# Combining the expert results of a small audio model: the third addition of every tile moves from GpSimd to VectorE

## The chip, the cores and the metric

The kernel runs on one core of a Trainium2 chip. The metric is the device time of one execution in microseconds (us). Kernels are compared by the median of several executions.

## What is computed

Eight sequences of 375 frames with 128 features pass through three blocks. A convolution over 5 frames leaves 371 rows of 256 values per sequence. Causal attention with 16 heads follows, and then a mixture of 16 experts, of which every row uses 4, beside one shared expert. Each block's result is added to its input. The end of the reference is what the change concerns:

```
top_w, top_idx = jax.lax.top_k(probs, TOP_K)
top_w = top_w / jnp.sum(top_w, axis=-1, keepdims=True)
...
moe_out = jnp.einsum('ted,te->td', eout, combine)
shared = jax.nn.silu(xf @ sw1.T) * (xf @ sw3.T) @ sw2.T
return (moe_out + shared).reshape(bsz, seq_len, dim)
...
h = h + _L0_ffn_ref(_layernorm(h, axis=-1), ...)
```

So a row of the output is the sum of five rows of 256 values: four weighted expert results and the residual row, which by then holds the shared expert's part as well.

## The kernel before

A sequence's 371 rows are three tiles (`NT`) of 128, 128 and 115 rows, so there are `B * NT` = 24 tiles. Convolution and attention of the eight sequences run as a software pipeline. Routing then sorts the rows by expert. The expert slots follow: TensorE multiplies tiles of gathered rows by an expert's weights, VectorE scales the products (line 1417), and GpSimd scatters them by indirect DMA (line 1604) to `results` in HBM. There the four results of one row lie side by side, 4 KB together.

The last stage begins when the last scatter has landed. It has four parties:

- SyncE loads `results` tile by tile into `yc` (line 499): 128 partitions with 4 KB each. `yc` has `GATHERED` = 8 places. The load of tile n waits until the first addition of tile n-8 has read its place.
- VectorE makes the first two additions, by the function `pairs` (line 1452: four rows into two, 512 values per partition, into `pair_sum`, 2 places) and the function `choices` (line 1459: two into one, 256 values, into `choice_sum`, `SUMMED` = 6 places). The loop at line 1462 issues `pairs(n)` and then `choices(n-1)`. Before `pairs(n)` it waits for `choices(n-2)`, which is the instruction just ahead.
- GpSimd makes the third addition (line 1618: `choice_sum` plus the tile of `resid` into `total`, 256 values, 6 places). It waits for the store of tile n-6, which read the place.
- ScalarE's queue stores `total` to the output (lines 1066 and 1068; the 115-row tiles in two parts, of 112 and 3 rows). It computes nothing in this stage.

```
for n in range(B * NT):
    if n >= GATHERED:
        sp.wait_ge(pair_ready, n - GATHERED + 1)
    load(n)
...
for n in range(B * NT):
    b, t = n // NT, n % NT
    act.wait_ge(total_ready, n + 1)
    row, even = T * b + 128 * t, ROWS[t] // 16 * 16
    act.dma_start(out_d[row:row + even], total[0:even, n % SUMMED, :]).then_inc(out_sent[n % SUMMED], 16)
```

The functions that the change touches:

Of the kernel before, what the change touches and what calls it, by code (L numbers as in the profile page):

```python
# [8 lines left out]
B, T_IN, FEAT = 8, 375, 128  # L9
CONTEXT = 5  # L10
T = T_IN - (CONTEXT - 1)
D = 256
KC = D // 128
NT = -(-T // 128)
TP = NT * 128
ROWS = [min(128, T - 128 * t) for t in range(NT)]
# [49 lines left out]
GATHERED, SUMMED = 8, 6  # L66
# [9 lines left out]
ALU = mybir.AluOpType  # L76
# [52 lines left out]
def build(nc, xT_d, convw_d, vec_d, cols_d, qkb_d, wqkv_d, wo_d, gate_d, w13_d, w2_d, out_d):  # L129
    with ExitStack() as ctx:  # L130
        def sb(name, shape, dt=F32):
            return ctx.enter_context(nc.sbuf_tensor(name, shape, dt))
# [4 lines left out]
        def sem(name):  # L137
            return ctx.enter_context(nc.semaphore(name))
# [28 lines left out]
        resid = sb("resid", [128, B * NT, D])  # L167
# [96 lines left out]
        total = sb("total", [128, SUMMED, D])  # L264
        yc = sb("yc", [128, GATHERED, TOPK, D])
        pair_sum = sb("pair_sum", [128, 2, 2, D])
        choice_sum = sb("choice_sum", [128, SUMMED, D])

        work, ex, mx, pv = ps("work"), ps("ex"), ps("mx"), ps("pv")

# [38 lines left out]
        pair_ready, choice_ready, total_ready = sem("pair_ready"), sem("choice_ready"), sem("total_ready")  # L309
        out_sent = [sem(f"out_sent{i}") for i in range(SUMMED)]  # L310
# [14 lines left out]
        def out_parts(n):  # L325

            return sum(16 * (2 if ROWS[m % NT] % 16 else 1) for m in range(n % SUMMED, n, SUMMED))
# [745 lines left out]
        def _(dve):  # L1073
# [354 lines left out]
            for j in range(TIGHT, SLOTS):  # L1428
                slot(j)
                n = j - LAST_ROUTE  # L1430
# [18 lines left out]
            def pairs(n):  # L1449
                r, i = ROWS[n % NT], n % GATHERED  # L1450
                dve.wait_ge(yc_in[i], 16 * (n // GATHERED + 1))
                nc.vector.tensor_tensor(pair_sum[0:r, n % 2], yc[0:r, i, 0:2], yc[0:r, i, 2:4], ALU.add).then_inc(pair_ready, 1)

            def choices(n):
                r = ROWS[n % NT]
                dve.wait_ge(pair_ready, n + 1)
                if n >= SUMMED:
                    dve.wait_ge(total_ready, n - SUMMED + 1)
                nc.vector.tensor_tensor(choice_sum[0:r, n % SUMMED, :], pair_sum[0:r, n % 2, 0], pair_sum[0:r, n % 2, 1],
                                        ALU.add).then_inc(choice_ready, 1)  # L1460

            for n in range(B * NT):
                if n >= 2:
                    dve.wait_ge(choice_ready, n - 1)
                pairs(n)
                if n:
                    choices(n - 1)
            choices(B * NT - 1)


        @block.gpsimd
        def _(pool):
# [137 lines left out]
                if j >= SENDS_AT and (j - SENDS_AT) % 2 == 0 and (j - SENDS_AT) // 2 < NT * TOPK:  # L1610
                    send(n2s[1], (j - SENDS_AT) // 2, late_sent)

            for n in range(B * NT):
                r = ROWS[n % NT]
                pool.wait_ge(choice_ready, n + 1)
                if n >= SUMMED:
                    pool.wait_ge(out_sent[n % SUMMED], out_parts(n))
                nc.gpsimd.tensor_tensor(total[0:r, n % SUMMED, :], choice_sum[0:r, n % SUMMED, :], resid[0:r, n, :],  # L1618
                                        ALU.add).then_inc(total_ready, 1)


# [32 lines left out]
```

## Time and profile before

| | |
|---|---|
| median of 3 executions | 715.1 us (714.01 to 715.34) |
| the profiled execution | 712.47 us |
| its span, first to last instruction | 710.7 us |
| busy in the span: TensorE, VectorE, ScalarE, GpSimd | 83%, 68%, 47%, 58% |
| the last stage, from the first load's issue to the end of the span | 661.75 to 710.7 us |

Times within the span are counted from its start. Durations, waits and start times of the rows come from that one execution. "Idle before" an instruction is the time that its engine had nothing to do, and the name behind the arrow is what ended it. A DMA row's last number is the time from issue to landing. The shares of the whole span say little on this change, since TensorE has no work in the last stage; that stage is read by itself.

### The profile page before, as it was taken

Reading aid. Unit: us, or ns where it says so; the run is one execution under the profiler, and the core shown is the slowest. Engines: PE = TensorE matmul, PEld = TensorE weight load, DVE = VectorE, ACT = ScalarE, POOL = GpSimd, SP = SyncE. Lnnn points to the kernel's source line nnn. Section 1 sums busy time; section 2 is a strip of 40 time slices with the busy share of each in tenths; the row PEclk is TensorE's granted clock in tenths of the full one; section 3 lists DMA queues with packets and bytes.
Section 4 is the critical chain, followed back from the end, with each engine's and each line's share of the span. In section 5 each row is a group of like instructions: output and inputs, shape, how many; then the busy total and the mean of one; then the engine's idle time right before and its main releaser. Section 6 shows DMA issues by size and latency. Waiting matters only on the chain.

```text
span 710.7 us, 14796 instructions
## 1 busy us (share of the span) xinstructions
PE 590.7 (83%) x4416; PEld 441.9 (62%) x4416; DVE 483.1 (68%) x1712; ACT 335.0 (47%) x837; POOL 414.1 (58%) x643
## 2 busy tenths in 40 slices
PE   5957999998999989889889779998999999999000
PEld 4633655755656656557545458787889999998000
DVE  3456775786776867867867555476766777777495
ACT  1301454463463453543646255457566777776000
POOL 5330354534875956848938365546677666666474
PEclk9867999999999999999999999999999999999555
DMA  5263505717348156265189423335596555552795
GB/s 167 71 145 78 132 13 134 194 46 165 93 106 179 58 123 155 63 144 131 54 173 336 140 92 87 113 93 180 178 299 180 168 162 147 171 169 67 271 412 197
DMA packets 65503, 104.54 MB, mean 147 GB/s; under 512 B 13544, under 2 KB 52407, under 8 KB 65041
## 3 DMA queue, kind: packets, MB, share of 16 engines
q1 hardware_dynamic: 48673, 73.96, 39.0%
q0 software_dynamic: 11840, 24.98, 10.2%
q10 hardware_dynamic: 4912, 4.65, 2.0%
q8 instruction: 37, 0.61, 0.4%
q14 instruction: 41, 0.34, 0.2%
HBM read 60.21 MB, written 44.95 MB: 148 GB/s over the span
## 4 chain that ended last, share of the span: by engine, by line
PE 42%; POOL 14%; DVE 13%; issue 5%; ACT 3%; DMA 1%; ACTq 0%; SPq 0%; POOLq 0%; DVEq 0%
PE ex L838 13%; PE pv L846 7%; PE work L818 4%; POOL expert_rows L1520 4%; PE pv L615 4%; POOL total L1618 3%; PE mx L838 3%; PE work L651 2%; POOL P L1531 2%; DVE nmax L1176 2%; POOL rstd L1553 1%; DVE nmax L1179 1%; POOL hcur L1540 1%; PE work L631 1%; POOL resid L1548 1%
## 5 line engine op out<-in xcount | busy, mean ns | idle before, releaser
L1604 POOL DMA_INDIRECT results<-scaled,place_i x108 | 105.4, 976 | 59.9 <-issue 41.7
L1520 POOL DMA_INDIRECT expert_rows<-n,row_i x96 | 101.8, 1060 | 20.5 <-issue 18.7
L838 PE MATMUL ex<-rowsT,w_now 128*128 128x128 f32 x816 | 108.7, 276 | 3.0 <-ACT rowsT L1021 1.2
L838 PEld LDWEIGHTS ex<-rowsT,w_now 128*128 128x128 f32 x816 | 99.2, 192 | 5.8 <-issue 4.1
L1531 POOL TENSOR_SCALAR_AFFINE_SELECT P<-P 128x256 f32<-128x256 f32 x128 | 52.8, 412 | 63.0 <-ACT P L899 61.7
L1176 DVE TENSOR_REDUCE nmax<-mx 128x1 f32<-128x371 f32 x128 | 68.8, 538 | 21.2 <-PE mx L585 20.4
L846 PE MATMUL pv<-w,hidden 128*128 (+1 forms) x264 | 79.8, 384 | 2.4 <-DVE scaled L1417 1.5
L1021 ACT ACTIVATE rowsT<-work 128x256 f32<-128x256 f32 x132 | 50.6, 384 | 48.0 <-PE work L818 47.5
L897 ACT ACTIVATE P<-ex 128x371 f32<-128x371 f32 x128 | 60.8, 475 | 26.1 <-PE ex L600 24.5
L1038 ACT ACTIVATE w_now<-w 128x512 f32 x108 | 67.4, 624 | 7.2 <-PE ex L838 5.3
L1384 DVE TENSOR_TENSOR hidden<-silu,ex 128x128 f32<-128x128 f32 x108 | 31.1, 288 | 44.7 <-ACT silu L1050 44.6
L1553 POOL TENSOR_TENSOR rstd<-mv,neg_half 128x1 f32<-128x1 f32 (+1 forms) x48 | 27.9, 581 | 57.6 <-DVE mv L1250 55.8
L899 ACT ACTIVATE P<-ex 128x371 f32<-128x371 f32 x128 | 61.1, 478 | 0.0
L631 PE MATMUL work<-convw,xT 128*128 128x256 f32 (+1 forms) x240 | 59.3, 399 | 0.0
L651 PE MATMUL work<-n1T,wqk 128*128 128x371 f32 x128 | 50.8, 526 | 3.4 <-DVE r L1210 2.8
L1179 DVE TENSOR_REDUCE nmax<-mx 128x1 f32<-128x256 f32 x128 | 53.0, 414 | 0.0
L1559 POOL TENSOR_TENSOR qkp<-r,qkp 128x371 bf16<-128x371 f32 x32 | 27.3, 867 | 42.8 <-ACT qkp L923 42.6
L1417 DVE TENSOR_SCALAR scaled<-pv,factor 128x256 f32<-128x256 f32 x108 | 51.7, 478 | 0.5 <-PE pv L846 0.5
L818 PE MATMUL work<-ident,rows 128*128 128x128 f32 x264 | 51.7, 278 | 0.0
L631 PEld LDWEIGHTS work<-convw,xT 128*128 128x128 f32 (+1 forms) x240 | 46.2, 199 | 7.1
L615 PE MATMUL pv<-P,V 128*32 128x371 f32 (+2 forms) x768 | 47.3, 379 | 3.0 <-POOL P L1534 3.0
L584 PE MATMUL mx<-mask_bf,ident_bf 128*128 128x115 bf16 x128 | 28.3, 221 | 21.7 <-DVE nmax L1176 16.2
(210 smaller groups left out, 1330.4 us busy)
## 6 DMA issues: line engine op xcount, KB each, us to landing
rows<-expert_rows SPq DMA_DIRECT2D x108, 134.5 KB, 2.2
yc<-results SPq DMA_DIRECT2D x24, 512.0 KB, 10.9
qk_scratch<-qkp SPq DMA_DIRECT2D x16, 576.0 KB, 3.9
Qs<-qk_scratch SPq DMA_DIRECT2D x96, 96.0 KB, 3.2
w<-w_in SPq DMA_DIRECT2D x3, 2176.0 KB
Ks<-qk_scratch SPq DMA_DIRECT2D x16, 288.0 KB, 5.0
Ks<-qk_scratch SPq DMA_DIRECT2D x16, 192.0 KB, 5.4
expert_rows<-n SPq DMA_DIRECT2D x24, 128.0 KB, 4.4
```

What stands on the lines that cost most here:

```text
L615: mm = pe.matmul(pv[32 * j:32 * j + VW, values_bank(s, g), q0:T], V[p][:, kt, h, :], probs, start=(kt == 0), stop=(kt == NT - 1))
L631: mm = pe.matmul(w[0:ROWS[t], 0:D], xT[:, 128 * t + c:128 * t + c + ROWS[t]], convw[:, c, :], start=(c == 0), stop=(c == CONTEXT - 1))
L651: mm = pe.matmul(w[:, 0:T], wqk[:, c, qk, 128 * half:128 * (half + 1)], n1T[:, c, 0:T], start=(c == 0), stop=(c == KC - 1))
L818: mm = pe.transpose(rowT_place(j)[:, 128 * c:128 * (c + 1)], rows[:, u, 128 * c:128 * (c + 1)], ident[:])
L838: mm = pe.matmul(hid_place(j)[:, units], w, rowsT[:, j % 2, 128 * c:128 * (c + 1)], start=(c == 0), stop=(c == KC - 1))
L846: pe.matmul(y_place(j), hidden[:, j % 2, :], w2[:, bass.ds(expert[n], 1), :].rearrange("p a d -> p (a d)") if kind == "expert" else w2[:, ...
L899: nc.scalar.activation(P[:, h % 8, 1, :], ex[:, 1, 0:T], ACT.Exp).then_inc(exp_done, 1)
L1038: nc.scalar.activation(w13_now[:, n % 2], w13[:, :, bass.ds(expert[n], 1), :].rearrange("p c a h -> p c (a h)"), ACT.Copy).then_inc(w13_co ...
L1176: nc.vector.tensor_reduce(nmax[:, 2, h:h + 1], mx[:, 0, 0:T], AX.X, ALU.max, negate=True).then_inc(mxa_done, 1)
L1520: nc.gpsimd.indirect_dma_start(out=expert_rows, out_offset=bass.IndirectOffsetOnAxis(ap=row_i[0:ROWS[t], n:n + 1], axis=0), in_=n2[0:ROWS[ ...
L1531: nc.gpsimd.affine_select(out=blocks, in_=blocks, pattern=[[0, 2], [1, 128]], compare_op=ALU.is_ge, fill=0.0, base=0, channel_multiplier=-1)
L1604: nc.gpsimd.indirect_dma_start(out=results, out_offset=bass.IndirectOffsetOnAxis(ap=place_i[:, u:u + 1], axis=0), in_=scaled[:, u, :], in_ ...
```

## The change

All three additions of a tile are VectorE's. A new function `totals` makes the third one; GpSimd's loop is gone. The new loop issues `pairs(n)`, `choices(n-1)`, `totals(n-2)`. `choice_sum` has 3 places in place of 6. The wait for the store of tile n-6 stands in `totals`, on VectorE.

```diff
-        choice_sum = sb("choice_sum", [128, SUMMED, D])
+        choice_sum = sb("choice_sum", [128, 3, D])
...
             def pairs(n):
                 r, i = ROWS[n % NT], n % GATHERED
                 dve.wait_ge(yc_in[i], 16 * (n // GATHERED + 1))
+                if n >= 2:
+                    dve.wait_ge(choice_ready, n - 1)
                 nc.vector.tensor_tensor(pair_sum[0:r, n % 2], yc[0:r, i, 0:2], yc[0:r, i, 2:4], ALU.add).then_inc(pair_ready, 1)
 
             def choices(n):
                 r = ROWS[n % NT]
                 dve.wait_ge(pair_ready, n + 1)
+                if n >= 3:
+                    dve.wait_ge(total_ready, n - 2)
+                nc.vector.tensor_tensor(choice_sum[0:r, n % 3, :], pair_sum[0:r, n % 2, 0], pair_sum[0:r, n % 2, 1],
+                                        ALU.add).then_inc(choice_ready, 1)
+
+            def totals(n):
+                r = ROWS[n % NT]
+                dve.wait_ge(choice_ready, n + 1)
                 if n >= SUMMED:
-                    dve.wait_ge(total_ready, n - SUMMED + 1)
-                nc.vector.tensor_tensor(choice_sum[0:r, n % SUMMED, :], pair_sum[0:r, n % 2, 0], pair_sum[0:r, n % 2, 1],
-                                        ALU.add).then_inc(choice_ready, 1)
-
-            for n in range(B * NT):
+                    dve.wait_ge(out_sent[n % SUMMED], out_parts(n))
+                nc.vector.tensor_tensor(total[0:r, n % SUMMED, :], choice_sum[0:r, n % 3, :], resid[0:r, n, :],
+                                        ALU.add).then_inc(total_ready, 1)
+
+            for n in range(B * NT + 2):
+                if n < B * NT:
+                    pairs(n)
+                if 1 <= n <= B * NT:
+                    choices(n - 1)
                 if n >= 2:
-                    dve.wait_ge(choice_ready, n - 1)
-                pairs(n)
-                if n:
-                    choices(n - 1)
-            choices(B * NT - 1)
+                    totals(n - 2)
...
-            for n in range(B * NT):
-                r = ROWS[n % NT]
-                pool.wait_ge(choice_ready, n + 1)
-                if n >= SUMMED:
-                    pool.wait_ge(out_sent[n % SUMMED], out_parts(n))
-                nc.gpsimd.tensor_tensor(total[0:r, n % SUMMED, :], choice_sum[0:r, n % SUMMED, :], resid[0:r, n, :],
-                                        ALU.add).then_inc(total_ready, 1)
```

VectorE's order in the steady part of the last stage, before; `yc_in` tells that a load has landed, the other names tell which addition is done:

```order
L1459 TENSOR_TENSOR choice_sum<-pair_sum 128x256 [waits total_ready,pair_ready]
L1452 TENSOR_TENSOR pair_sum<-yc 115x512 [waits yc_in1,choice_ready]
L1459 TENSOR_TENSOR choice_sum<-pair_sum 128x256 [waits total_ready,pair_ready]
L1452 TENSOR_TENSOR pair_sum<-yc 128x512 [waits yc_in2,choice_ready]
L1459 TENSOR_TENSOR choice_sum<-pair_sum 115x256 [waits total_ready,pair_ready]
```

VectorE at the same place with the change; `out_sent` tells that a store has landed:

```order
L1461 TENSOR_TENSOR choice_sum<-pair_sum 128x256 [waits total_ready,pair_ready]
L1469 TENSOR_TENSOR total<-choice_sum,resid 115x256 [waits out_sent2,choice_ready]
L1454 TENSOR_TENSOR pair_sum<-yc 115x512 [waits choice_ready,yc_in1]
L1461 TENSOR_TENSOR choice_sum<-pair_sum 128x256 [waits total_ready,pair_ready]
L1469 TENSOR_TENSOR total<-choice_sum,resid 128x256 [waits out_sent3,choice_ready]
L1454 TENSOR_TENSOR pair_sum<-yc 128x512 [waits choice_ready,yc_in2]
L1461 TENSOR_TENSOR choice_sum<-pair_sum 115x256 [waits total_ready,pair_ready]
```

Between a `choices` and the next `pairs` there is now a `totals`, with a wait for a store.

The end of VectorE's program, before:

```order
L1452 TENSOR_TENSOR pair_sum<-yc 115x512 [waits yc_in7,choice_ready]
L1459 TENSOR_TENSOR choice_sum<-pair_sum 128x256 [waits total_ready,pair_ready]
L1459 TENSOR_TENSOR choice_sum<-pair_sum 115x256 [waits total_ready,pair_ready]
L130 UNCONDITIONAL_BRANCH
```

The end of VectorE's program with the change:

```order
L1454 TENSOR_TENSOR pair_sum<-yc 115x512 [waits choice_ready,yc_in7]
L1461 TENSOR_TENSOR choice_sum<-pair_sum 128x256 [waits total_ready,pair_ready]
L1469 TENSOR_TENSOR total<-choice_sum,resid 128x256 [waits out_sent3,choice_ready]
L1461 TENSOR_TENSOR choice_sum<-pair_sum 115x256 [waits total_ready,pair_ready]
L1469 TENSOR_TENSOR total<-choice_sum,resid 128x256 [waits out_sent4,choice_ready]
L1469 TENSOR_TENSOR total<-choice_sum,resid 115x256 [waits out_sent5,choice_ready]
L130 UNCONDITIONAL_BRANCH
```

After the last `pairs` five additions follow on VectorE where there were two there and two on GpSimd. The orders of the other engines are as before, apart from GpSimd's 24 additions, which are gone.

## Rows read from the trace of the kernel before

**Rows 1.** The chain that ended last: start, us, what; its end.
```profile
659.49 2.07 DMA results<-scaled,place_i
663.07 6.35 DMA yc<-results
669.52 1.13 DVE pair_sum L1452
674.24 1.23 POOL total L1618
...
701.25 1.23 POOL total L1618
```

**Rows 2.** Timeline of the last stage, steady part: start, us, engine, line, operation.
```profile
677.37 0.69 DVE L1452 TENSOR_TENSOR pair_sum<-yc 115x512 f32<-115x512 f32 x1
677.42 1.23 POOL L1618 TENSOR_TENSOR total<-choice_sum,resid 128x256 f32<-128x256 f32 x1 [0.36 <-DVE choice_sum L1459]
677.98 0.94 DVE L1459 TENSOR_TENSOR choice_sum<-pair_sum 128x256 f32<-128x256 f32 x1
678.96 0.69 DVE L1452 TENSOR_TENSOR pair_sum<-yc 128x512 f32<-128x512 f32 x1
```

**Rows 3.** Timeline of the stage's beginning, where GpSimd is mostly idle.
```profile
667.06 0.42 DVE L1459 TENSOR_TENSOR choice_sum<-pair_sum 128x256 f32<-128x256 f32 x1
667.56 0.72 POOL L1618 TENSOR_TENSOR total<-choice_sum,resid 128x256 f32<-128x256 f32 x1 [7.10 <-DVE choice_sum L1459]
668.28 0.69 DVE L1452 TENSOR_TENSOR pair_sum<-yc 115x512 f32<-115x512 f32 x1 [0.80 <-DMA yc<-results]
668.31 4.36 ACTq L1066 DMA_DIRECT2D out<-total  x3
668.89 0.42 DVE L1459 TENSOR_TENSOR choice_sum<-pair_sum 128x256 f32<-128x256 f32 x1
...
670.58 0.41 DVE L1459 TENSOR_TENSOR choice_sum<-pair_sum 115x256 f32<-115x256 f32 x1
671.02 0.69 DVE L1452 TENSOR_TENSOR pair_sum<-yc 128x512 f32<-128x512 f32 x1
```

**Rows 4.** DMA issues, last us to landing: loads at 661.7, 665.8, 689.2; stores 668.3, 692.9.
```profile
yc<-results SPq DMA_DIRECT2D x1, 512.0 KB, 3.4
yc<-results SPq DMA_DIRECT2D x1, 512.0 KB, 10.7
yc<-results SPq DMA_DIRECT2D x1, 512.0 KB, 10.9
out<-total ACTq DMA_DIRECT2D x1, 128.0 KB, 5.8
out<-total ACTq DMA_DIRECT2D x1, 128.0 KB, 6.3
```

**Rows 5.** Windows: length, busy PE, PEld, DVE, ACT, POOL, clock, DMA share, GB/s.
```profile
667.00:668.00 1.00, 0.00 (x0) 0.00 (x0) 0.48 (x2) 0.00 (x0) 0.44 (x1) 0.50 1.02 414
668.00:669.00 1.00, 0.00 (x0) 0.00 (x0) 0.72 (x2) 0.00 (x0) 0.28 (x1) 0.50 1.05 430
670.00:698.00 28.00, 0.00 (x0) 0.00 (x0) 27.41 (x36) 0.00 (x0) 20.97 (x18) 0.50 1.04 411
703.00:704.00 1.00, 0.00 (x0) 0.00 (x0) 0.09 (x1) 0.00 (x0) 1.00 (x2) 0.50 0.39 131
```

**Rows 6.** Timeline of the stage's end.
```profile
701.21 0.69 DVE L1452 TENSOR_TENSOR pair_sum<-yc 115x512 f32<-115x512 f32 x1
701.81 1.28 DVE L1459 TENSOR_TENSOR choice_sum<-pair_sum 128x256 f32<-128x256 f32 x2
702.84 1.51 POOL L1618 TENSOR_TENSOR total<-choice_sum,resid 128x256 f32<-128x256 f32 x2 [0.36 <-DVE choice_sum L1459]
704.75 0.33 ACTq L1068 DMA_DIRECT2D out<-total  x1
```

**Rows 7.** DMA issues of 655 to 711 us: count, KB each, median us to landing.
```profile
out<-total ACTq DMA_DIRECT2D x16, 128.0 KB, 5.7
out<-total ACTq DMA_DIRECT2D x8, 112.0 KB
out<-total ACTq DMA_DIRECT2D x8, 3.0 KB
```

## The prediction

> **What bounds the kernel now.** I read the chain of waits first, then the timeline of the last stage, then its DMA. The reader is to see in the chain [rows 1] that from 674 us on every step is the third addition on GpSimd, one after the other, up to the last. The step between two of them is the same all the way: (701.25 - 674.24) / 17 = 1.589 us a tile. The timeline shows what sets it [rows 2]: VectorE's first addition takes 0.69 us, its second 0.94, and the next first addition starts 1.59 after the one before, with no wait between. So VectorE is full and GpSimd is not (0.36 us idle per tile).
>
> VectorE is full only because the two engines hold each other up. With GpSimd idle the second addition takes 0.42 us in place of 0.94; GpSimd's takes 0.72 where it runs nearly alone and 1.23 beside VectorE [rows 2, 3]. So 0.52 us of VectorE's 1.59 is lost to its neighbour.
>
> The third view is the DMA, and it decides. A load that finds an empty queue lands 3.4 us after its issue. In the steady part a load takes 10.7 to 10.9 us [rows 4], so it spends most of that behind others: 10.9 / 1.59 is about 7 loads under way, of 8 places. The 16 engines' packets fill 1.04 of the time, at 411 GB/s, over the whole of 670 to 698 us [rows 5]. A queue that always holds seven loads runs as fast as it can, so its pace can be read from landings. Load 8 is issued at about 665.8 and lands at 665.8 + 10.7 = 676.5; load 23, the last, at 689.2 + 10.9 = 700.1 [rows 4]. That is 23.6 / 15 = **1.573 us a tile, 1% less than VectorE's 1.589**. VectorE is the bound, the DMA is right behind it, and it has run ahead by little: the last load lands at 700.1 and its first addition starts at 701.21 [rows 6], a slack of 1.1 us.
>
> **The change, part by part.**
>
> GpSimd's 24 additions and their waits go, and with them the mutual delay. VectorE gets 24 more additions of 256 values. I price one by the nearest row, VectorE's second addition without GpSimd: 0.42 us [rows 3].
>
> What VectorE needs per tile is bounded from both sides. A first addition is followed by a second 0.61 us after its start (668.28 to 668.89), so 0.08 of its 0.69 is overlapped; if the short ones overlap as much, each takes 0.34, and the tile 0.61 + 2 x 0.34 = 1.29 us. A short one whose successor waits for its result is followed after 0.44 (670.58 to 671.02) [rows 3]; with that for both, and 0.69 + 0.03 for the first, the tile takes 1.60. The upper end doesn't apply, since in the new order no addition waits for the one just ahead of it, except the very last: `pairs(n)` waits for `choices(n-2)`, `totals(n-2)` for `choices(n-2)`, both one round back. I take 1.3 to 1.5, below 1.573. So **the DMA becomes the bound in the steady part, at 1.573 us**, and VectorE waits for loads.
>
> The steady part then gives only the slack: the last load lands when it did, 700.1, and its first addition starts at once. That is 1.1 us.
>
> Does the landing itself move? Loads and stores share the engines. The loads alone went at 414 GB/s (667 to 668 us, ahead of the first store) [rows 3, 5], 524 kB / 414 = 1.27 us a tile, so a tile's store costs the loads 1.573 - 1.27 = 0.30 us. The first store starts later than before: `totals(0)` stands behind `choices(1)` of 668.89, so it ends near 669.7, where the store began at 668.31 [rows 3]; 1.4 us, or 0.9 store less in the loads' way, 0.27 earlier. Later VectorE runs up to 1.1 us ahead of its old times, 0.7 store more, 0.2 later. I take nothing and keep 0.3 both ways.
>
> The end after the last landing gets shorter. Before, from the start of the last first addition to the end of the last total: 701.21 to 702.84 + 1.51 = 704.35, 3.14 us [rows 6]. Now five short additions follow the first: 0.61 + 4 x 0.34 + 0.42 = 2.39, or with 0.44 for each step 2.79. I take 2.5, so 0.6 us less (0.35 to 0.75). The stores behind it, issue of the last at 704.75, are ScalarE's as before and move along.
>
> The other edits: `choice_sum` with 3 places delays nobody, as its reader is now the same engine one round later. The wait for the store of tile n-6 stands ahead of the next `pairs` on VectorE, and behind that `pairs` wait SyncE's loads. A store lands 5.8 to 6.3 us after its issue [rows 4]. Six tiles at 1.573 are 9.4 us; less 0.42 for the addition and 0.03 to the issue (667.56 + 0.72 = 668.28, store at 668.31 [rows 3]) leaves 9.0. The wait is over by some 2.7 us before it is reached, so it costs nothing; that slack is its cover. SyncE's order and GpSimd's queue of DMAs ahead of the stage stay.
>
> **The sum:** 1.1 + 0.6 = 1.7 us less, with ends of 1.1 + 0.35 - 0.3 = 1.15 and 1.1 + 0.75 + 0.3 = 2.15. The profiled execution took 712.47 (a span of 710.7 and 1.8 around it); it would be 710.8. Its time lies 2.6 below the median of the runs, 715.1. Taken off the median, the forecast is **713.4 us**, a gain of 0.24%. A measurement of this kernel can tell about 0.2%, or 1.43 us, from no change; so the forecast is on the near side of that line.
>
> **The rivals.**
>
> *The DMA has a reserve.* For one microsecond it moved 430 GB/s [rows 5]. A tile is 512 KB of load and (16 x 128 + 8 x 115) / 24 = 124 KB of store [rows 4, 7], 651 kB, which at 430 is 1.514 us. Then the 15 loads from the eighth on land 15 x 0.059 = 0.9 us earlier: a gain of 2.6, **712.5 us**. Against it stands the queue that was never short of loads and still moved 411 over 28 us. The Trainium skill (DMA: Bandwidth & Descriptors, Where 436 GB/s comes from) puts the ceiling of the 16 ports at 435 GB/s and says that for HBM to SBUF the HBM's share of a core, about 358, binds. By 435 a tile would take 1.50 us, an estimate, and the time would be near 712.3; by 358 the stage could not have run as fast as it did, and with 411 measured the trace contradicts that figure here.
>
> *The DMA is no bound at all.* The 10.9 us would then be mere delay, and VectorE's 1.29 us would set the pace, for some 22 rounds: 22 x (1.589 - 1.29) + 0.6 = 7.2 us, **708 us**. For it: no wait for a load shows in the steady part. Against it: a load alone lands in 3.4 us.
>
> *No change.* The last three totals now follow each other within a microsecond, where one tile's store took about 131 kB / 131 GB/s = 1.0 us of the queue near the end [rows 5]. If that is the stores' own pace and not that of their issue, those of tiles 21 to 23 queue on each other. The total of 21 ends at 700.1 + 0.61 + 0.34 + 0.42 = 701.5; the store of 23 then begins 2.0 later, at 703.5, and not right behind its total at 700.1 + 2.5 = 702.6. That eats 0.9 of the 1.7 us, and leaves **714.3 us**, 0.11%. Against it: loads and stores together moved three times as much just before.
>
> *Slower.* The wait for stores in `totals` becomes the bound. It decides from the point at which a store takes over 9.0 us to land: more stores under way beside faster loads could do it. At 10 us the six places give (10 + 0.45) / 6 = 1.74 us a tile, 0.15 above the old pace; over the 18 tiles that wait 2.7 us, less the 0.6 of the end: **717.2 us**. It is the change's one new dependence: a VectorE that stands at `totals` can't free `yc`. Against it: 5.8 us for the first store and 6.3 for one near the end [rows 4], a slow climb.
>
> That the change doesn't do what it says can be left out: the order of instructions shows 24 more additions on VectorE and none on GpSimd in this stage.
>
> **How the numbers follow.** The forecast, with the upper part of its ends over the line of 0.2%, has 0.50; the DMA's reserve 0.10; a free DMA 0.04; no change, by the stores' queue or because a part of the slack is not had, 0.28; slower 0.08. The lower end of the forecast (1.15 us) would be told as the same, which takes 0.04 from it. So faster 0.60, same 0.32, slower 0.08. The range: from the reserve with the runs' own spread of some 0.6 us, 711.9, to no change at all with the little by which the highest run stood above the median (0.24), 715.3. It leaves out the free DMA and the slower case, 0.12, and some for the runs.
>
> **What would show it.** In the profile after, `pairs` should idle before it in each round and be released by the load, some 0.1 to 0.3 us; its step should be 1.57, the second and third additions 0.42 us each, the DMA share still 1.04, loads still above 10.5 us to landing. The chain of waits should name the DMA in place of GpSimd. The last load should land at 700.1 on this profile's clock, give or take 0.3, and the last total end 2.4 to 2.8 later. Wrong would be: a step below 1.53 (the DMA had a reserve), idle time ahead of `totals` released by a store, or the last store landing over 2.5 us after its issue.

## The result and the profile after

The changed kernel takes **708.27 us** (median of 6 executions, 707.83 to 708.58) against 714.86 us for the kernel before: a ratio of 0.9908, with a 95% interval of 0.9895 to 0.9921. The forecast was 713.4 us, with a range down to 711.9. It had the direction right and the size wrong: the gain is 6.6 us where 1.7 was expected. The time is near that of the rival "the DMA is no bound at all" (708 us), but the profile shows that it wasn't that rival.

| | before | after |
|---|---|---|
| the profiled execution, its span | 712.47, 710.7 us | 707.83, 706.1 us |
| first load issued | 661.75 | 661.92 |
| last first addition starts | 701.21 | 701.17 |
| last total ends | 704.35 | 703.54 |
| SyncE has seen all stores | 706.6 | 705.7 |
| end of the span | 710.7 | 706.1 |

The table already tells where the time was won. The stage reaches its last tile at the same time as before; 0.8 to 0.9 us are gained behind that, and 3.7 of the span's 4.6 only after the last store has landed: from SyncE's readiness to the end it is 4.1 us before and 0.4 after.

The chain that ended last, after (start, us, what). It answers to [rows 1]: GpSimd's additions are gone from it, and the DMA's loads stand in their place.

```profile
659.65 2.08 DMA results<-scaled,place_i
665.41 10.33 DMA yc<-results
676.48 12.06 DMA yc<-results
689.29 11.86 DMA yc<-results
```

Timeline of the steady part, after (start, us, engine, line, operation, idle before and what ended it), to be read beside [rows 2]:

```profile
680.52 0.69 DVE L1454 TENSOR_TENSOR pair_sum<-yc 128x512 f32<-128x512 f32 x1 [0.22 <-DMA yc<-results]
681.13 0.42 DVE L1461 TENSOR_TENSOR choice_sum<-pair_sum 128x256 f32<-128x256 f32 x1
681.47 0.42 DVE L1469 TENSOR_TENSOR total<-choice_sum,resid 115x256 f32<-115x256 f32 x1
682.10 0.69 DVE L1454 TENSOR_TENSOR pair_sum<-yc 115x512 f32<-115x512 f32 x1 [0.22 <-DMA yc<-results]
```

The second addition takes 0.42 us where it took 0.94, the third one 0.42; starts are 0.61 and 0.34 apart, the lower end that was priced. And yet the step is 682.10 - 680.52 = 1.58 us, hardly less than the 1.59 before: each round VectorE waits 0.2 us for a load. The window and the DMA issues after (last number: us from issue to landing) show the saturated DMA of [rows 5] again, and stores that take longer than in [rows 7]:

```profile
677.00:701.00 24.00, 0.00 (x0) 0.00 (x0) 20.57 (x46) 0.00 (x0) 0.00 (x0) 0.50 1.04 408
```

```profile
yc<-results SPq DMA_DIRECT2D x24, 512.0 KB, 11.2
out<-total ACTq DMA_DIRECT2D x16, 128.0 KB, 7.2
```

All stores together (us to landing: least, median, most), before and after:

```profile
DMA to landing us min/median/max: 1.7/5.7/6.3
```

```profile
DMA to landing us min/median/max: 1.7/7.2/8.2
```

So where is the time? The instructions that carry no work of the kernel show it. They all stand under line 130, the end of every engine's program (columns: line, engine's queue, operation, count: ns min/median/max, first and last start; the other engines' last semaphores are left out). Before:

```profile
L130 POOLq EVENT_SEMAPHORE  x2: 17/17/17, 710.5 to 710.6; - x2
L130 PEldq DRAIN  x1: 718/718/718, 657.2 to 657.2; - x1
L130 DVEq DRAIN  x1: 1199/1199/1199, 701.9 to 701.9; - x1
L130 POOLq DRAIN  x1: 7358/7358/7358, 703.1 to 703.1; - x1
L130 ACTq DRAIN  x1: 233/233/233, 705.1 to 705.1; - x1
L130 SPq COMPARE_BRANCH  x1: 38/38/38, 706.6 to 706.6; - x1
L130 SPq DRAIN  x1: 7/7/7, 706.7 to 706.7; - x1
```

After, without the engines whose rows are much as before, and GpSimd's last scatter:

```profile
L130 POOLq EVENT_SEMAPHORE  x2: 17/17/17, 705.9 to 706.0; - x2
L130 POOLq DRAIN  x1: 7637/7637/7637, 659.1 to 659.1; - x1
L130 DVEq DRAIN  x1: 674/674/674, 702.9 to 702.9; - x1
L130 SPq COMPARE_BRANCH  x1: 38/38/38, 705.7 to 705.7; - x1
```

```profile
659.65 0.97 POOL L1615 DMA_INDIRECT results<-scaled,place_i  x1 [0.30 <-issue]
```

Every engine closes with a drain. Its row can begin while the engine's last instruction still runs, so what counts is how far it ends behind that instruction. GpSimd's is by far the longest: 703.1 + 7.36 = 710.5 us, 6.1 us past the end of its last addition (704.35). SyncE had seen the last store at 706.6 and then stood until GpSimd came. After the change GpSimd's last instruction is a scatter that ends at 659.65 + 0.97 = 660.6; its drain ends at 659.1 + 7.64 = 666.7, again 6.1 us later, under the loads. SyncE's own waits say the same; before and after:

```profile
SPq L130 <- PEq L130: 3.9, 1, 3.9
```

```profile
SPq L130 <- PEq L130: 0.2, 1, 0.2
```

(The name behind the arrow is an inference and the wrong engine: TensorE's drain had ended at 657.9 us. The 3.9 us are what counts.) The Trainium skill (VectorE: DVE Perf Modes, The DRAIN you can't avoid) puts the drains at a program's beginning and end at about 12 ns on all five engines; SyncE's 7 ns are of that size, GpSimd's 7,358, of which 6.1 us lie behind its last addition, are not, and here the measurement decides.

### The profile page after: what moved, and what is told of

Same layout as the page of the kernel before. It is cut to its first block, busy times and chain, and to the rows that moved or that the text cites. A ratio compares the mean times of both kernels' runs of the same rounds, so it can differ in the third digit from the quotient of the medians.

```text
span 706.1 us, 14799 instructions
## 1 busy us (share of the span) xinstructions
PE 589.1 (83%) x4416; PEld 440.3 (62%) x4416; DVE 479.7 (68%) x1736; ACT 334.8 (47%) x837; POOL 386.5 (55%) x619
## 4 chain that ended last, share of the span: by engine, by line
PE 39%; DVE 13%; POOL 11%; DMA 6%; issue 5%; ACT 3%; SPq 2%; POOLq 0%; DVEq 0%; ACTq 0%
PE ex L838 11%; PE pv L846 6%; DMA yc<-results 5%; PE work L818 4%; POOL expert_rows L1531 4%; PE pv L615 4%; PE mx L838 3%; PE work L651 2%; POOL P L1542 2%; DVE nmax L1176 2%; POOL rstd L1564 1%; DVE nmax L1179 1%; POOL hcur L1551 1%; POOL resid L1559 1%; PE work L631 1%
## 5 line engine op out<-in xcount | busy, mean ns | idle before, releaser
L631 PEld LDWEIGHTS work<-convw,xT 128*128 128x128 f32 (+1 forms) x240 | 45.4, 196 | 6.9
```

Of the source, the lines that this page charges most:

```text
L631: mm = pe.matmul(w[0:ROWS[t], 0:D], xT[:, 128 * t + c:128 * t + c + ROWS[t]], convw[:, c, :], start=(c == 0), stop=(c == CONTEXT - 1))
```

## The experiments

Theory A: the gain is that of the predicted steps in the stage (the loads' slack and the shorter end, 1.7 us) plus GpSimd's closing drain, which no longer lies behind the last addition. Theory B: cheaper additions made the stage faster, and the end is only moved along.

### The kernel before, once more

No edit.

> The kernel before, unchanged, profiled once more. Theory A (GpSimd's own end: its closing drain runs some 6.1 us past its last instruction, and all engines wait for it): the span again ends about 6.3 us after GpSimd's last addition, near 710.7 us, whatever the stage ahead of it does. Theory B (the additions became cheaper, and the stage with them): says nothing of the end; a drain of another length would speak for B. Open: the profiled execution (712.47) lay 2.4 us below the median of the others; a second profile tells if that belongs to the drain or to the stages ahead.

The ratio is 0.9998 (0.9982 to 1.0014), and the profile has a span of 710.4 us.

```profile
L130 POOLq DRAIN  x1: 7360/7360/7360, 702.8 to 702.8; - x1
L130 SPq COMPARE_BRANCH  x1: 38/38/38, 706.4 to 706.4; - x1
```

GpSimd's last total ends at 702.52 + 1.51 = 704.03, its drain at 702.8 + 7.36 = 710.2: 6.1 us again, as A expects. On the open point the profiles speak for the stages ahead: over all profiles here the first load is issued anywhere from 659.1 to 664.9 us, while the distance from GpSimd's last instruction to the end of its drain doesn't vary. That the executions without a profile differ for the same reason isn't shown. So profiles are compared from the first load on, below.

### GpSimd kept to the end, with next to no work

In the changed kernel, behind GpSimd's last scatter:

```diff
+            pool.wait_ge(total_ready, B * NT)
+            nc.gpsimd.memset(neg_half[:], -0.5)
```

> The changed kernel, and GpSimd waits for the last total and then does one memset of 128 values, which nobody reads. All additions stay with VectorE. Theory A: the last total ends at 703.5, the drain lies behind the memset, so the span ends near 703.6 + 0.1 + 6.1 + 0.2 = 710.0 us, 3.9 us above the changed kernel, and most of the gain is gone. Theory B: the additions are as cheap as before, so 706.1 us, no change from the changed kernel.

The ratio to the kernel before is 0.9967 (0.9954 to 0.9981), against 0.9908 and 0.9930 for the changed kernel (below). GpSimd's timeline has the memset, and line 130 its drain:

```profile
701.54 0.10 POOL L1625 MEMSET neg_half<- 128x1 f32 x1 [42.06 <-DVE total L1469]
```

```profile
L130 POOLq DRAIN  x1: 6247/6247/6247, 701.5 to 701.5; - x1
L130 SPq COMPARE_BRANCH  x1: 37/37/37, 703.7 to 703.7; - x1
```

The memset ends at 701.64, the drain at 707.75, 6.1 us later. SyncE was ready at 703.7 and the span ends at 708.0. (The expected 710.0 was reckoned on the clock of the profile after; here the first load is issued 1.15 us earlier, and from there SyncE is ready 0.9 us sooner.) A memset of 0.1 us that nobody needs costs about 4 us in the profile, and 2.6 to 4.2 us by the ratios, as A says. By B it would have cost nothing. The next run has the wait alone, without the memset.

> The changed kernel, and GpSimd waits for the last total, with no instruction behind that wait. Theory A in the form that the drain costs 6.1 us from whenever GpSimd comes to it: 709.9 us as with the memset. Theory A in the form that the drain finishes 6.1 us after GpSimd's last working instruction (a scatter near 660.6 us): 706.1 us. Theory B: 706.1 us.

The ratio is 0.9977 (0.9960 to 0.9994). The profile shows:

```profile
L130 POOLq DRAIN  x1: 6119/6119/6119, 702.1 to 702.1; - x1
L130 SPq COMPARE_BRANCH  x1: 38/38/38, 704.2 to 704.2; - x1
```

The drain takes 6.1 us from when GpSimd comes to it, after more than 40 us without any work. So it isn't the tail of the last instruction; in this program it is a fixed price of GpSimd's end. A late wait pays it as a late addition does.

### Only the last additions moved

In the kernel before, VectorE makes the third addition of the last tile, or of the last six; GpSimd makes the others as before (`FIRST` is 23 or 18).

```diff
-            for n in range(B * NT):
+            for n in range(FIRST):
                 r = ROWS[n % NT]
                 pool.wait_ge(choice_ready, n + 1)
...
+                if n - 2 >= FIRST:
+                    totals(n - 2)
```

> The kernel before, but the third addition of the last tile alone is VectorE's. Theory A: GpSimd's last addition is that of tile 22, about 0.75 us earlier, so the span is about 0.75 us shorter, near 709.9 us. Theory B: a 24th part of the gain, 0.2 us.

The ratio is 0.9985 (0.9973 to 0.9997), 1.1 us less, with an interval too wide to tell 0.75 from 0.2. The profile decides:

```profile
L130 POOLq DRAIN  x1: 7015/7015/7015, 700.1 to 700.1; - x1
L130 SPq COMPARE_BRANCH  x1: 38/38/38, 704.3 to 704.3; - x1
```

The drain ends at 700.15 + 7.01 = 707.2, 6.1 us behind GpSimd's last addition (700.18 + 0.84 = 701.02), SyncE is ready at 704.3, and the span ends at 707.4. One tile less on GpSimd is one addition less in front of the drain.

> The kernel before, but the third additions of the last six tiles are VectorE's; GpSimd makes 18, beside VectorE, as slowly as before. Theory A: GpSimd's last addition ends near 696 us, its drain near 702.3, ahead of the last store's landing; so nearly the whole gain is there, a span of 706.1 to 706.9 us. Theory B: a quarter of the gain, 1.2 us, so 709.5 us.

The ratio is 0.9930 (0.9906 to 0.9954), the same as that of the changed kernel when it was timed again (below), with 18 of 24 additions still on GpSimd.

```profile
L130 POOLq EVENT_SEMAPHORE  x2: 17/17/17, 707.9 to 708.0; - x2
L130 POOLq DRAIN  x1: 7405/7405/7405, 697.7 to 697.7; - x1
L130 SPq COMPARE_BRANCH  x1: 38/38/38, 707.7 to 707.7; - x1
```

Here the drain ends at 705.1 and SyncE is ready at 707.7; nobody waits for GpSimd any more. Cheaper additions in the first 18 tiles as well add nothing that can be told apart within this interval of 1.7 us to either side, and from the first load to the end the two profiles differ by under 1 us (last table). B would have had 1.2 us here; it falls. The same profile shows the mutual delay within one kernel. These are VectorE's second additions just before GpSimd's last addition ends, at 698.99, and after it:

```profile
698.32 0.95 DVE L1459 TENSOR_TENSOR choice_sum<-pair_sum 128x256 f32<-128x256 f32 x1
699.91 0.42 DVE L1459 TENSOR_TENSOR choice_sum<-pair_sum 128x256 f32<-128x256 f32 x1
```

### Half of each load, before and after

```diff
-                sp.dma_start(yc[:, i].rearrange("p k d -> p (k d)"),
+                sp.dma_start(yc[:, i, 0:2].rearrange("p k d -> p (k d)"),
...
-                             .rearrange("(p k) d -> p (k d)", k=TOPK)).then_inc(yc_in[i], 16)
+                             .rearrange("(p k) d -> p (k d)", k=TOPK)[:, 0:2 * D]).then_inc(yc_in[i], 16)
...
-                nc.vector.tensor_tensor(pair_sum[0:r, n % 2], yc[0:r, i, 0:2], yc[0:r, i, 2:4], ALU.add).then_inc(pair_ready, 1)
+                nc.vector.tensor_tensor(pair_sum[0:r, n % 2], yc[0:r, i, 0:2], yc[0:r, i, 0:2], ALU.add).then_inc(pair_ready, 1)
```

> The kernel before with half of each load: two of the four expert results of a row are loaded, and the first addition adds these two to themselves; results 3 and 4 are left out of the sum. Operations and shapes on the engines are as before. If the engines set the pace before (first and second addition and GpSimd's delay, 1.589 us a tile), the step stays 1.59 us. If the DMA did, it falls to about 0.95 us or to what the engines then need.

> The changed kernel with half of each load, results 3 and 4 left out of the sum as in the run of the kernel before. If the DMA sets the pace of the changed kernel at 1.58 us a tile, the step falls to VectorE's own time, 0.61 + 2 x 0.34 = 1.29 us, and the stage is some 6 us shorter. If something else does, the step stays at 1.58.

The kernel before keeps its step; its single run took 714.55 us. Its timeline has the same 1.59 us between first additions, though a load now lands in 3.8 us (median) and not in 10.9:

```profile
679.45 0.69 DVE L1452 TENSOR_TENSOR pair_sum<-yc 115x512 f32<-115x512 f32 x1
679.49 1.23 POOL L1618 TENSOR_TENSOR total<-choice_sum,resid 128x256 f32<-128x256 f32 x1 [0.36 <-DVE choice_sum L1459]
680.06 0.94 DVE L1459 TENSOR_TENSOR choice_sum<-pair_sum 128x256 f32<-128x256 f32 x1
...
681.04 0.69 DVE L1452 TENSOR_TENSOR pair_sum<-yc 128x512 f32<-128x512 f32 x1
```

The changed kernel's falls to 1.27, with no wait left between additions:

```profile
679.72 0.68 DVE L1454 TENSOR_TENSOR pair_sum<-yc 115x512 f32<-115x512 f32 x1
...
680.32 0.41 DVE L1461 TENSOR_TENSOR choice_sum<-pair_sum 128x256 f32<-128x256 f32 x1
...
680.65 0.41 DVE L1469 TENSOR_TENSOR total<-choice_sum,resid 128x256 f32<-128x256 f32 x1
680.99 0.68 DVE L1454 TENSOR_TENSOR pair_sum<-yc 128x512 f32<-128x512 f32 x1
```

So before, the two engines' mutual delay set the pace, and after, the DMA; the two bounds lay within 1% of each other. The loads' queue has the same number of packets with half loads (3456 from 655 us on), so it is the bytes that count. The single run of the changed kernel with half loads took 701.63 us; its span from the first load is 699.9 - 663.1 = 36.8 us against 44.2 with whole loads.

### The changed kernel again, and a version beyond it

> The changed kernel, unchanged, timed against the kernel before on one chip in the same rounds. Theory A (drain out of the way 3.8 us, end of the additions and stores 0.9, slack of the loads up to 1.1): 4.7 to 5.8 us less, a ratio of 0.9919 to 0.9934. The 6.6 us of the first comparison would then hold a part that belongs to the stages ahead. In the profile the drain ends 6.1 us after the last scatter.

The ratio is 0.9930 (0.9914 to 0.9946), 5.0 us less. The first comparison had 0.9895 to 0.9921; the two have 0.9914 to 0.9921 in common, 5.6 to 6.1 us. The smaller one lies in what A expects (0.9919 to 0.9934), the larger a little beyond. The profile has the drain's end 6.1 us behind the last scatter, which ends at 658.82 + 0.97 = 659.8:

```profile
L130 POOLq DRAIN  x1: 7637/7637/7637, 658.3 to 658.3; - x1
L130 SPq COMPARE_BRANCH  x1: 38/38/38, 704.6 to 704.6; - x1
```

Since the loads' bytes are the bound after the change, the last run halves them without leaving anything out:

```diff
-        results = nc.dram_tensor("results", (TOPK * (B * T + 128 - ROWS[-1]), D), F32, kind="Internal").ap()
+        results = nc.dram_tensor("results", (TOPK * (B * T + 128 - ROWS[-1]), D), BF16, kind="Internal").ap()
...
-        scaled = sb("scaled", [128, DEEP, D])
+        scaled = sb("scaled", [128, DEEP, D], BF16)
...
-        yc = sb("yc", [128, GATHERED, TOPK, D])
+        yc = sb("yc", [128, GATHERED, TOPK, D], BF16)
```

> The changed kernel with the scaled expert results kept in bfloat16: half the bytes in each load of the last stage, nothing left out, but the four summands are rounded to 8 bits. If the DMA's bytes set the pace at 1.58 us a tile, a tile needs about 8 x (80 + 46) ns = 1.0 us of each DMA engine, VectorE's 1.27 to 1.29 us becomes the step, and the stage is 22 x 0.3 = 6.6 us shorter than with the change alone: 12 us below the kernel before, a ratio near 0.983. If the number of packets, not their bytes, sets the pace, the step stays at 1.58 and the time is that of the changed kernel.

The ratio is 0.9811 (0.9789 to 0.9832), 699.89 us against 712.57: the fastest kernel here that computes the whole sum, 13 us below the kernel before. VectorE's step is that of the half loads, and in the steady part nothing waits for a load:

```profile
680.51 0.68 DVE L1455 TENSOR_TENSOR pair_sum<-yc 128x512 f32<-128x512 bf16 x1
681.11 0.41 DVE L1462 TENSOR_TENSOR choice_sum<-pair_sum 128x256 f32<-128x256 f32 x1
681.45 0.41 DVE L1470 TENSOR_TENSOR total<-choice_sum,resid 115x256 f32<-115x256 f32 x1
681.78 0.68 DVE L1455 TENSOR_TENSOR pair_sum<-yc 115x512 f32<-115x512 bf16 x1
```

The price is precision: four summands of each output are rounded to bfloat16. Whether that is wanted is not a question of time.

### The profiles side by side

From the first load's issue, in us. The first load's issue and SyncE's readiness (the start of its COMPARE_BRANCH) are rows of each profile; the drain's end is its start plus its duration.

| kernel | first load | SyncE ready | GpSimd's drain ends | span ends | first load to SyncE ready | ... to the end |
|---|---|---|---|---|---|---|
| before | 661.75 | 706.6 | 710.5 | 710.7 | 44.9 | 49.0 |
| before, again | 660.97 | 706.4 | 710.2 | 710.4 | 45.4 | 49.4 |
| after | 661.92 | 705.7 | 666.7 | 706.1 | 43.8 | 44.2 |
| after, again | 661.08 | 704.6 | 665.9 | 705.0 | 43.5 | 43.9 |
| after, late memset | 660.77 | 703.7 | 707.8 | 708.0 | 42.9 | 47.2 |
| after, late wait | 660.79 | 704.2 | 708.2 | 708.4 | 43.4 | 47.6 |
| last tile moved | 659.11 | 704.3 | 707.2 | 707.4 | 45.2 | 48.3 |
| last six moved | 664.67 | 707.7 | 705.1 | 708.1 | 43.0 | 43.4 |

The end is 0.2 to 0.4 us behind whichever is later, SyncE or GpSimd's drain, in all eight.

## Why the prediction was wrong

**The bound and the steady part: right.** VectorE was full by its neighbour's delay, the DMA right behind. After the change the step is 1.58 us, VectorE idles 0.2 us per round before `pairs`, released by the load, the DMA share is 1.04, and loads take above 10.5 us. Neither rival, the DMA's reserve or the free DMA, showed. Only the DMA's pace was put a little too fast: over the last 15 tiles the four profiles with all additions on VectorE have 1.583 to 1.591 us a tile, not 1.573.

**The end of the additions: right, at its lower end.** From the start of the last first addition to the last total it is 703.54 - 701.17 = 2.37 us where 2.39 to 2.79 was priced and 3.14 was before. It gives 0.8 us and not 0.6, and to SyncE's readiness 0.9.

**The slack: there in the mean, but not in the profile after.** From the first first addition to the last it took 701.21 - 665.12 = 36.1 us before; in the profile after 701.17 - 665.62 = 35.55, of which 1.30 went into a wait for the third tile's load, near the stage's start. So the last load did not land at 700.1 but near 701.1. From the first load to the last first addition it is 39.5 and 39.9 us in the two profiles of before, and 39.3, 39.0, 38.3 and 38.7 in the four with all additions on VectorE: 0.85 us less in the mean, where 1.1 was forecast. Nearly all of it is won ahead of the ninth tile's first addition, which comes after 15.85 and 15.0 us; from there the pace is the old one.

**The sum of both: met, by luck to the tenth.** In the table, the mean distance from the first load to SyncE's readiness is 45.1 us for the two profiles of before and 43.4 for the same four: 1.7 us, the forecast's sum. But the slack gave 0.25 less than forecast and the end 0.3 more, and profiles of one kernel differ by 0.3 to 0.6 us in this distance.

**The step that failed: the end of the program was taken to move along with the last store.** The prediction listed the rows up to the store issued at 704.75 and took the stretch from there to 710.7 as given. It is 6 us long, and this store lands in under 2. Of the 4.1 us from SyncE's readiness to the end, 3.7 were GpSimd's drain, and with GpSimd's loop the drain moved away. The sum lacked a term of about 3.7 us; 1.7 + 3.7 = 5.4, between the two comparisons' 5.0 and 6.6. The chain in [rows 1] didn't show it, but it doesn't end at 701.25, as it stands there. Its last two pieces are

```profile
702.84 0.83 POOL total L1618
703.67 0.68 POOLq L130
```

That ends at 704.35, 6.4 us before the span does, and on GpSimd's line 130, not on a store: a hint that the end of the program hung on GpSimd. The rows of line 130 and SyncE's wait of 3.9 us gave the size.

**The slower rival came nearer than thought.** Stores took 7.2 us (median) and at most 8.2 to land, against 5.7 and 6.3 before; the limit was 9.0. `totals` waited for no store, but of the 2.7 us of cover 0.8 was left.

Three things stay open: what GpSimd waits for in its 6.1 us, whether a program without its indirect DMAs has that drain too, and whether more than 8 places for the loads would quicken them, against which the DMA share of 1.04 speaks; none of them was tried. The remaining 1.2 us by which the first comparison exceeds 5.4 is not explained either; the stages ahead of the first load vary by more than that.

## What to carry to other kernels

Look at what lies between the last useful landing and the end of the span, engine by engine, before costing anything at the end of a kernel: an engine with a long closing drain should finish early and not hold the last work, or even a last wait. And where two bounds lie within 1% of each other, removing one gives only its slack; the next gain has to come from the other, here the bytes of the loads.

## What was not expected of the hardware

GpSimd's closing drain ends 6.1 us after it is reached, in all eleven profiles and whatever came ahead of it (an addition, a memset, a scatter, 40 us of waiting). SyncE's takes 0.007 us and ScalarE's 0.23; VectorE's row shows 0.4 to 1.2 us, but it ends within 0.1 us of VectorE's last addition. And a tile's load with its share of stores still takes 1.58 us when VectorE is ready 0.2 us earlier, at 408 GB/s: the DMA was at its limit although VectorE did not wait for it in the steady part before.
